# Output stores and the wo evacuation moved to ScalarE in a dilated attention and FFN layer

**Trace summary.** How to read it: one execution, slowest core, us unless ns; L and a number is a source line. 1 busy time by engine, 2 the same in 40 slices (tenths; PEclk the granted TensorE clock), 3 DMA queues, 4 the chain that set the end, 5 groups by cost and what they waited for, 6 DMA issues and landing times.

```text
span 4226.6 us, 36260 instructions; the slowest of 8 cores (4183.7 to 4226.6 us)
## 1 busy us (share of the span) xinstructions
PE 2687.8 (64%) x12867; PEld 1279.5 (30%) x12867; DVE 1158.7 (27%) x2036; ACT 762.5 (18%) x1441; POOL 274.8 (7%) x245
## 2 busy tenths in 40 slices
PE   0224499446964589545964489634984579644994
PEld 0122244122422244222432234222431234222441
DVE  1112411233122521234122421134212431134112
ACT  0001310122111221122111321023111221023111
POOL 1110000100011000110001000110001000110001
PEclk9998699667987699767987689866997679866997
DMA  7886022430234112330234112430224212440222
GB/s 159 160 159 154 25 75 85 125 115 30 80 115 139 35 61 88 113 125 28 79 90 164 50 50 73 135 117 25 80 80 157 82 40 71 130 135 25 71 90 100
DMA packets 197136, 392.50 MB, mean 93 GB/s; under 512 B 42808, under 2 KB 55120, under 8 KB 192352
## 3 DMA queue, kind: packets, MB, share of 16 engines
q1 hardware_dynamic: 165824, 329.32, 24.4%
q0 software_dynamic: 31136, 60.88, 7.4%
HBM read 356.57 MB, written 60.82 MB: 99 GB/s over the span
## 4 chain that ended last, share of the span: by engine, by line
PE 57%; DVE 13%; DMA 11%; ACT 7%; issue 6%; POOL 4%; SPq 0%; DVEq 0%; ACTq 0%; POOLq 0%
PE pd L753 16%; PE pg L687 16%; PE pu L693 15%; POOL x_tm L809 3%; DMA out<-x_tm 3%; PE pq L400 2%; PE pkv L400 2%; ACT xh_tm L214 2%; DMA qkvo<-scr_q 2%; DMA xhB<-wg 2%; ACT t_sb L649 2%; DVE x_tm L446 2%; PE ptr L223 2%; DVE y_sb L766 1%; DMA xhB<-wu 1%
## 5 line engine op out<-in xcount | busy, mean ns | idle before, releaser
L753 PE MATMUL pd<-ring_d,h_sb 128*128 128x512 bf16 x3072 | 682.2, 385 | 295.1 <-DMA ring_d<-scr_d 281.6
L687 PE MATMUL pg<-xhB,ring_g 128*128 128x512 bf16 x3072 | 759.8, 392 | 7.6 <-DVE xhB L230 7.6
L693 PE MATMUL pu<-xhB,ring_u 128*128 128x512 bf16 x3072 | 728.1, 380 | 0.0
L709 DVE TENSOR_TENSOR h_sb<-silu_sb,pu 128x512 bf16<-128x512 f32 x384 | 264.2, 688 | 1101.1 <-ACT silu_sb L704 1101.1
L753 PEld LDWEIGHTS pd<-ring_d,h_sb 128*128 128x128 bf16 x3072 | 303.3, 99 | 674.0 <-issue 324.6
L704 ACT ACTIVATE silu_sb<-pg 128x512 f32<-128x512 f32 x384 | 229.3, 597 | 1137.9 <-PE pu L693 1137.8
L687 PEld LDWEIGHTS pg<-xhB,ring_g 128*128 128x128 bf16 x3072 | 307.9, 101 | 390.1 <-issue 48.4
L693 PEld LDWEIGHTS pu<-xhB,ring_u 128*128 128x128 bf16 x3072 | 302.5, 98 | 368.8 <-issue 11.4
L223 PE MATMUL ptr<-identb,xh_tm 128*128 128x128 bf16 x1024 | 109.4, 274 | 449.8 <-ACT xh_tm L214 445.9
L809 POOL TENSOR_TENSOR x_tm<-t_sb,x_tm 128x1024 f32<-128x1024 f32 x64 | 150.1, 2346 | 2664.7 <-DVE bn_sb L779 2606.6
L400 PE MATMUL pq<-xhB,qkvo 128*128 128x256 bf16 x512 | 100.8, 379 | 305.9 <-ACT v_sb L491 155.3
(11 more groups left out here) (78 smaller groups left out, 1410.9 us busy)
## 6 DMA issues: line engine op xcount, KB each, us to landing
ring_d<-scr_d SPq DMA_DIRECT2D x384, 256.0 KB, 2.6
ring_g<-scr_g SPq DMA_DIRECT2D x192, 256.0 KB, 2.6
ring_u<-scr_u SPq DMA_DIRECT2D x192, 256.0 KB, 2.9
x_tm<-x POOLq DMA_DIRECT2D x64, 512.0 KB, 4.4
qkvo<-scr_q SPq DMA_DIRECT2D x32, 1024.0 KB, 5.9
qkvo<-scr_q SPq DMA_DIRECT2D x64, 512.0 KB, 5.7
out<-x_tm SPq DMA_DIRECT2D x64, 512.0 KB, 3.0
scr_q<-qkvo SPq DMA_DIRECT2D x4, 2048.0 KB, 8.1
```

What stands on the lines that cost most here:

```text
L687: P.op("tensor", lambda t, slot=slot, gsl=gsl, nt=nt, kcc=kcc, pg=pg: t.matmul(pg[:, 512 * gsl:512 * gsl + 512], ring_g[:, D * slot + 128 ...
L693: P.op("tensor", lambda t, slot=slot, gsl=gsl, nt=nt, kcc=kcc, pu=pu: t.matmul(pu[:, 512 * gsl:512 * gsl + 512], ring_u[:, D * slot + 128 ...
L709: P.op("vector", lambda v, gsl=gsl, ssl=ssl, hc=hc, nt=nt, pu=pu: v.tensor_mul(h_sb[:, D * hc + 512 * nt:D * hc + 512 * nt + 512], silu_sb ...
L753: P.op("tensor", lambda t, ji=ji, j=j, hf=hf, kcc=kcc, slot=slot, pd=pd: t.matmul(pd[ji][:, 512 * hf:512 * hf + 512], h_sb[:, D * kcc + 12 ...
```

**Timings so far.**

| | before |
|---|---|
| device time, median of 2 runs | 4252.99 us (4227.48 to 4278.49) |
| the profiled execution's own time | 4228.24 us |
| its span, slowest core (7) | 4226.6 us |
| TensorE matmul busy | 2687.8 us (64%) |
| VectorE busy | 1158.7 us (27%) |
| ScalarE busy | 762.5 us (18%) |
| GpSimd busy | 274.8 us (7%) |
| mean granted TensorE clock, core 7 | 0.827 |
| DMA traffic, mean | 93 GB/s |

**Reference program.**

```python
# x: [32, 2048, 1024] f32; 16 heads of 64; segments of 512, dilation 4; HIDDEN 3072
x = x + _layernorm(_L0_attn_ref(_layernorm(x), Wq, bq, Wk, bk, Wv, bv, Wo, bo))
x = x + _layernorm(_L0_ffn_ref(_layernorm(x), w_gate, w_up, w_down))

# attention: each head looks at every fourth position of its segment
scores = jnp.einsum('bnshd,bnshd->bnsh', Qs, Ks) * scaling
probs = jax.nn.softmax(scores, axis=2)        # over the 128 positions
attn = probs[..., None] * Vs                  # scattered back, then @ Wo + bo

# ffn: int weights, scaled by 1/127
h = jax.nn.silu(gate) * up
return jnp.einsum('bsh,dh->bsd', h, wd)
```

**Patch.** The evacuation of pao to ao_sb goes from VectorE to ScalarE, with the waits that belong to it, and the output stores are issued by ScalarE instead of SyncE.

```diff
@@ attention, wo of a tile
-                            P.wait("tensor", vc, M.get(("aoc", 2 * rr + s2 - 1, hf), 0))
+                            P.wait("tensor", ac, M.get(("aoc", 2 * rr + s2 - 1, hf), 0))
...
-                        P.wait("vector", ac, M.get(("ln2apply", j - 2), 0))
+                        P.wait("scalar", vc, M.get(("aostats", j - 2), 0))
                         for hf in range(2):
-                            P.wait("vector", tc, M[("wo_h", j, hf)])
-                            P.op("vector", lambda v, jsl=jsl, hf=hf, pao=pao: v.tensor_copy(
+                            P.wait("scalar", tc, M[("wo_h", j, hf)])
+                            P.op("scalar", lambda s, jsl=jsl, hf=hf, pao=pao: s.activation(
                                 ao_sb[:, D * jsl + 512 * hf:D * jsl + 512 * hf + 512],
-                                pao[:, 512 * hf:512 * hf + 512]), vc)
-                            M[("aoc", 2 * rr + s2, hf)] = vc.n
-                        M[("aocopy", 2 * rr + s2)] = vc.n
+                                pao[:, 512 * hf:512 * hf + 512], AF.Copy), ac)
+                            M[("aoc", 2 * rr + s2, hf)] = ac.n
+                        M[("aocopy", 2 * rr + s2)] = ac.n
+                        P.wait("vector", ac, M[("aocopy", 2 * rr + s2)])
                         P.wait("vector", vc)
...
+                        M[("aostats", j)] = vc.n
@@ down projection, after the residual sum of a tile
-                        P.wait("sync", gc, M[("resid4", j)])
-                        P.op("sync", lambda sy, b=b_local, n=n, rr=rr, j=j: sy.dma_start(
+                        P.wait("scalar", gc, M[("resid4", j)])
+                        P.op("scalar", lambda s, b=b_local, n=n, rr=rr, j=j: s.dma_start(
                             out=out_d[b, n * 512 + rr:(n + 1) * 512:4, :],
                             in_=x_tm[:, D * j:D * j + D]), dos[jsl], 16)
```

**Estimate beforehand.** TensorE was taken to idle behind ring_d and qkvo loads queued after waiting stores. Gains of 256 + 62 + 40 = 358 us from 4227 gave about 3870; with some loss allowed, 3875 us was predicted, range 3825 to 3965.

**Outcome.** Change in run time: -6.4%.

The changed kernel takes 0.936 of the time of the kernel before (95% interval 0.932 to 0.940): of the latter's 4228 us that is 3957 us. The profiled executions took 3945 us and 4228 us. The median of all runs of the changed kernel, 3993 us, is higher because in some executions the cores of one die ran at a lower clock; the ratio leaves these out.

What follows compares the result with a forecast made beforehand.

Steps and rivals of the forecast that it cites:

- The price of the freed gap: TensorE's idle time between the two down groups, waiting for ring_d: some 32 us go per unit, 256 us in eight.
- I allow some loss for that, and for a lower granted clock: Allowance, not sized separately, for group two sharing the DMA engines with stores and x loads, and for a lower clock.
- The allowance for a lower clock: Part of the unsized loss allowed on the summed gain, in case the granted clock falls.
- The change of unit: From down projection to next unit's projection: qkvo loads freed, xh_tm waits for last sum; 8.8 us each, 62 us in seven.
- ScalarE's waits: Down projection: small extra waits on ScalarE hide behind GpSimd's period of about 6.5 us a tile.
- The evacuation of wo: Leaves VectorE's serial chain: 1.26 us for the second tile of each pair, 40 us in 32 pairs.

**Why the direction and range held and the likeliest time was 70 to 80 us too low.**

**The main cause of the gain is the order in SyncE's queue.** Before, the first ring_d loads of the second down group were issued behind four output stores, each of which waited for a residual sum of GpSimd: TensorE stood idle about 35 us in each of eight units, 281.6 us in all. With the stores gone from that queue, the second groups with the gap before them took 393.7 us in place of 630.2, a gain of 236.5 us of the 286.4 us between the two traces of core 7. That it is the order and not the other engine or queue was shown directly: with all stores left on SyncE, but placed behind later ring_d loads, and nothing else changed, the stage took 373.8 us and the kernel 0.942 of the time before. The Trainium skill ("DMA: Bandwidth & Descriptors", section "Anatomy of one DMA — SWDGE (gpsimd) path") says that a DMA's semaphore wait is kept by the issuing sequencer and not by the DMA engines; by that, a store that waits holds up every later load of its issuer, and these runs agree.

**The price of the freed gap was right.** The forecast took some 32 us a unit, 256 us in all, from idle time less the four evacuations that still hold group two. With order alone changed, 256.4 us came (251.0 us on the mean of eight cores). That it meets the forecast so closely is in part luck: these groups still hold 10 us of waits for ring_d, and they save about as much that the forecast did not count, since TensorE no longer starts them at the lower clock (last section).

**The step that was mis-sized is "I allow some loss for that, and for a lower granted clock"**: the sum had 358 us, and the point of 3875 us left some 5 us for sharing the DMA engines and for the clock together. Shared traffic alone cost about 69 us on core 7 (24.4 + 44.9; 63 us on the mean of eight cores), in two places:

- Inside the second group ring_d came late: 24.4 us (393.7 us on core 7, and 369.3 us with stores and x loads cut to an eighth).
- Behind it VectorE began the evacuation 45.7 us late in all, 3.7 to 8.7 us at each of seven changes of unit. The forecast had no such term. VectorE's program puts the statistics of the next unit's first four tiles ahead of this evacuation. Before, the long gap gave their loads time; now the fourth x load took 8.7 us to land (core 1, second unit), where the next unit's 4 MB of qkvo loads, freed from behind the stores by the same change, went out within 4 us of it. Each link was tried alone: with the traffic cut the delay was 0.8 us; with the statistics moved behind the evacuation it was 0.9 us, and the kernel took 3900 us in the profiled run; with only the qkvo loads held back it was 11.6 us on the slowest core and 16.9 on the mean, so these loads make about two thirds of it. In the last case the changes of unit grew by 18 us, as the held loads then met the next store, so that holding loads back was worth little, while moving the statistics kept its whole gain.

The two places are not independent. With the stores alone moved, the second group was 9.5 us shorter than in the changed kernel and the delay 8.1 us longer (means of eight cores), since the evacuation waits for the x load in any case. By these sums a faster ring_d alone would have gained little here; that was not run.

The allowance for a lower clock was not needed: the mean granted clock rose, from 0.827 to 0.852 on core 7. In the idle gap of the second unit before it had been 0.56. A short dip of the clock in the second group cost 1.25 us in most units, about what the start at the lower clock behind the gap had cost before (last section).

The Trainium skill ("DMA: Bandwidth & Descriptors", section "Rules for kernel authors") says that DMAs from SyncE, ScalarE and GpSimd run on the same 16 DMA engines, so that spreading them over issuers adds none. The measured landings agree: the stores took 2.65 us with little beside them, at a change of unit, and 4.0 to 6.4 us during the second group (core 1, second unit).

**The change of unit was a little too high.** Forecast were 8.8 us in seven changes, 62 us; measured were 53.0 us, 7.6 each. The mechanism held: xh_tm starts when the last residual sum is done (1261.51 behind a sum that ends at 1261.05), 4.6 us before the projection. The forecast's new length was right, 35.5 us from evacuation to projection against 35.3 measured. What was high is the old length that it subtracted from: its 44.2 us were the longest of the seven changes of that core, which ranged from 41.0 to 44.2.

**ScalarE's waits do not quite hide.** ScalarE, which now issues the stores, waits for each residual sum before the next tile's norm. The forecast let these waits vanish behind GpSimd's period of about 6.5 us a tile. That holds while x loads follow the stores. Behind the last unit there are none; there the sums started 3.95 us apart before and 5.25 us apart now, since each norm stands behind the store of the tile before, and the tail grew from 35.2 to 39.1 us. With the stores on SyncE in another order it was 35.2 us.

**The evacuation of wo was right in mechanism, a little low in size.** Forecast were 40 us, 1.26 us for each of 32 pairs of tiles; measured were 45.6 us between the traces, and 44.4 us between the kernel with the stores alone moved (2546.3 us) and the changed one (2501.9 us), 1.4 us a pair. ScalarE's copy is also somewhat faster, 590 ns against 683 ns; that this makes the rest, through the first tile of each pair, was not tested.

**What to carry to other kernels.**

A transfer that waits for late work must not stand in an issuer's queue ahead of loads that could run; look for it where an engine idles long for a weight load while the DMA engines are mostly idle (here a share of 0.35 in the gap), and note that here reordering on the same queue was worth as much as another issuer (0.942 and 0.946 of the time before). When such a wait goes, list everything that the same queue frees at once, and what these transfers will meet. Look then at in-order work placed in the old gap, here statistics that wait for a load: what was free there can land on the critical path.

**What the runs showed of the hardware that was not expected.**

TensorE's granted clock dips early in the second group. The changed kernel, core 7, third unit, in steps of 5 us: busy time of TensorE (matmuls), granted clock, DMA share, GB/s.

```profile
1625.00:1630.00 5.00, 2.35 (x9) 0.98 0.36 100
1630.00:1635.00 5.00, 4.55 (x15) 0.68 0.17 52
1635.00:1640.00 5.00, 5.00 (x25) 1.00 0.51 119
```

TensorE went in pieces of two matmuls, with waits of 1.48 and 0.54 us for y_sb; then the clock fell for part of a step to the lower of its two levels (1.2 of 2.4 GHz; 0.68 is the mean of the step), and came back. The kernel with the stores alone moved has the same short waits and kept the full clock through the whole group (busy times of the five engines, then clock, DMA share, GB/s):

```profile
2099.00:2147.00 48.00, 41.88 (x189) 18.34 (x192) 15.37 (x29) 8.23 (x13) 11.74 (x8) 1.00 0.71 226
```

Over all 64 second groups of the eight cores, 51 to 55 dip in each of the four kernels that have the wo evacuation on ScalarE, and only 7 and 4 in the two that have it on VectorE (stores alone moved, order alone changed). In the groups that dip, the clock is mostly 0.93 to 0.97 over the group. A dip costs 1.25 us: with the traffic cut, where no group waits for ring_d, the groups with a dip took 46.3 us and those without 45.1 us on average. The kernel before paid about as much after its long gap, where the granted clock was 0.50 in the first 2 us of the group (columns as in the last row):

```profile
1254.00:1256.00 2.00, 2.00 (x5) 0.65 (x6) 0.00 (x0) 0.00 (x0) 0.11 (x1) 0.50 0.87 276
1256.00:1258.00 2.00, 2.00 (x9) 0.87 (x8) 0.00 (x0) 0.00 (x0) 0.00 (x0) 0.81 0.67 242
```

So the kernels without the dip gained about 1.3 us a unit from the clock, and the changed kernel did not. Why the dip goes with the place of the evacuation is open.

A second finding is in VectorE's 122 us. The norm's small instruction SCALAR_TENSOR_TENSOR takes 0.16 us by itself. In the kernel before, 266 of 1344 on the eight cores started while GpSimd's residual sum ran; every one of them ended when that sum ended, and took up to 2.0 us. One of them, on core 7:

```profile
1228.35 2.34 POOL L809 TENSOR_TENSOR x_tm<-t_sb,x_tm 128x1024 f32<-128x1024 f32 x1 [278.60 <-DVE bn_sb L779]
1229.30 1.41 DVE L796 SCALAR_TENSOR_TENSOR stats<-stats 128x1 f32<-128x1 f32 x1 [0.79 <-ACT stats L791]
```

In the changed kernel none starts there, and the instruction's total fell from 65.7 to 26.9 us on the slowest core. With the stores alone moved there is none either, with the order alone changed there are 225; so it goes with the stores on ScalarE, which now waits for the sum before it goes on with the next norm. That this shortens the kernel is not shown.

At the end of the second group the DMA engines ran full, which is where the fourth x load goes out (same core and unit as the first rows of this section):

```profile
1665.00:1670.00 5.00, 5.00 (x25) 1.00 0.91 325
1670.00:1675.00 5.00, 5.00 (x25) 1.00 1.03 356
```
